# Graph attention layer on 8 cores: later loads of the residual, and TensorE's jobs in another order

### What is the reference?

```python
q = heads(x @ Wq + bq); k = heads(x @ Wk + bk); v = heads(x @ Wv + bv)   # 16 heads of 32
scores = einsum('bhqd,bhkd->bhqk', q, k) / sqrt(32)      # 64 x 64 for each graph and head
scores = where(adj[:, None] == 0, -inf, scores)
out = einsum('bhqk,bhkd->bhqd', softmax(scores), v)      # back to (b, 64, 512)
y = x + out @ Wo + bo
result = (y - mean(y)) / sqrt(var(y) + 1e-5)             # x is (128, 64, 512), float32
```

### Which lines change?

The SyncE list holds back the bias rows and the residual until scores 3 are done (scores_done 4); before, it waited only for the copy of bv to DRAM. TensorE's list and BANK_TURNS are permuted: scores 2 and 3 now follow scores 0 and 1 after k6 instead of k5, value projection 2 stands between scores 5 and attention 0, value projection 3 between attention 1 and scores 6, and output projection 5 comes after attention 7. The lists of ScalarE, VectorE, GpSimd and the stores are permuted to match. WARM_UP_COLS gives a name to the 256 columns that the warm-up had already. No operation is added or dropped.

```diff
@@ -217,10 +218,10 @@
 
 
         BANK_TURNS = [
-            [("q", 0), ("k", 4), ("q", 5), ("k", 7), ("v", 2), ("a", 1), ("o", 3), ("v", 7), ("o", 6), ("o", 8)],
-            [("q", 1), ("k", 5), ("q", 6), ("v", 1), ("o", 0), ("a", 1), ("o", 2), ("a", 2), ("o", 5), ("o", 7)],
-            [("q", 2), ("q", 4), ("k", 6), ("a", 0), ("v", 3), ("v", 5), ("a", 2), ("a", 3)],
-            [("q", 3), ("v", 0), ("q", 7), ("a", 0), ("o", 1), ("v", 4), ("v", 6), ("o", 4), ("a", 3)]]
+            [("q", 0), ("k", 4), ("k", 7), ("v", 1), ("v", 3), ("a", 1), ("o", 3), ("v", 7), ("o", 5)],
+            [("q", 1), ("k", 6), ("q", 5), ("v", 2), ("o", 0), ("a", 1), ("a", 2), ("o", 4), ("o", 6)],
+            [("q", 2), ("k", 5), ("v", 0), ("q", 7), ("a", 0), ("o", 1), ("v", 5), ("a", 2), ("a", 3), ("o", 7)],
+            [("q", 3), ("q", 4), ("q", 6), ("a", 0), ("v", 4), ("o", 2), ("v", 6), ("a", 3), ("o", 8)]]
 
         def banks_of(job):
             return [bank for bank, jobs in enumerate(BANK_TURNS) if job in jobs]
@@ -305,26 +306,27 @@
             for i in range(P // DH):
                 sp.dma_start(bv_line.ap().rearrange("(c i q) -> i c q", c=CH, q=DH)[i],
                              biasesT[i * DH + 2 * CH:i * DH + 3 * CH, :]).then_inc(bv_line_in, 16)
+            sp.wait_ge(scores_done, 4)
+            sp.wait_ge(bv_line_in, 16 * P // DH)
+            sp.dma_start(bv_rows[:], bv_line.ap().partition_broadcast(P)).then_inc(bv_in, 16)
             sp.dma_start(bo_rows[:], bo.partition_broadcast(P)).then_inc(bo_in, 16)
             for g in range(PAIRS // 2):
                 sp.dma_start(resid[:, g * 2:(g + 1) * 2, :],
                              x_v[g * 2 * P:(g + 1) * 2 * P, :].rearrange("(t p) d -> p t d", p=P)
                              ).then_inc(resid_in[g], 16)
-            sp.wait_ge(bv_line_in, 16 * P // DH)
-            sp.dma_start(bv_rows[:], bv_line.ap().partition_broadcast(P)).then_inc(bv_in, 16)
             sp.wait_ge(w_lo_ready["k"], CH)
             transpose_across(0)
             transpose_across(1)
             transpose_across(2)
             transpose_across(3)
-            store(0)
             transpose_across(4)
             transpose_across(5)
+            store(0)
+            transpose_across(6)
+            transpose_across(7)
             store(1)
             store(2)
-            transpose_across(6)
             store(3)
-            transpose_across(7)
             store(4)
             store(5)
             store(6)
@@ -375,38 +377,38 @@
             nc.gpsimd.memset(eps_col[:], EPS).then_inc(consts_ready, 1)
             nc.gpsimd.memset(biases[:, 3 * CH:], 0.0).then_inc(consts_ready, 1)
             pool.wait_ge(consts_ready, 3)
+            shift(0)
             add_output_bias(0)
+            shift(1)
             add_output_bias(1)
             add_output_bias(2)
+            shift(2)
+            divide(0)
+            shift(3)
+            divide(1)
             add_output_bias(3)
-            shift(0)
-            shift(1)
+            divide(2)
             add_output_bias(4)
-            divide(0)
-            divide(1)
             add_output_bias(5)
-            shift(2)
-            shift(3)
-            add_output_bias(6)
-            add_output_bias(7)
-            divide(2)
             divide(3)
             shift(4)
+            add_output_bias(6)
             shift(5)
             negate_mean(0)
+            divide(4)
             inverse_deviation(0)
-            divide(4)
+            divide(5)
             negate_mean(1)
-            divide(5)
-            inverse_deviation(1)
+            add_output_bias(7)
             shift(6)
             shift(7)
             negate_mean(2)
+            divide(6)
+            inverse_deviation(1)
             inverse_deviation(2)
             negate_mean(3)
-            divide(6)
+            divide(7)
             inverse_deviation(3)
-            divide(7)
             negate_mean(4)
             inverse_deviation(4)
             negate_mean(5)
@@ -505,71 +507,71 @@
...
-            k_to_sbuf(6)
-            exponential(2)
             q_to_sbuf(7)
             exponential(3)
-            k_to_sbuf(7)
-            copy_diagonal(2)
+            copy_diagonal(0)
+            copy_diagonal(1)
             attention_hi(0)
             attention_hi(1)
+            exponential(4)
+            copy_diagonal(2)
+            exponential(5)
+            sum_squares(0)
             copy_diagonal(3)
-            exponential(4)
-            sum_squares(0)
-            exponential(5)
-            normalise(0)
             sum_squares(1)
             attention_hi(2)
             attention_hi(3)
             copy_diagonal(4)
-            normalise(1)
+            exponential(6)
             copy_diagonal(5)
-            exponential(6)
+            exponential(7)
+            normalise(0)
             sum_squares(2)
-            exponential(7)
-            normalise(2)
+            attention_hi(4)
+            attention_hi(5)
             sum_squares(3)
-            attention_hi(4)
-            normalise(3)
-            attention_hi(5)
             copy_diagonal(6)
             copy_diagonal(7)
+            normalise(1)
+            normalise(2)
+            attention_hi(6)
+            normalise(3)
             sum_squares(4)
+            attention_hi(7)
+            sum_squares(5)
             normalise(4)
-            attention_hi(6)
-            sum_squares(5)
-            attention_hi(7)
-            normalise(5)
             bring_in_square_root()
...
@@ -695,85 +697,85 @@
...
-            find_max(3)
-            sum_rows(2)
             sum_rows(3)
-            transpose_blocks(2)
-            v_to_sbuf(1)
-            transpose_blocks(3)
             mask_scores(4)
             mask_scores(5)
             find_max(4)
             v_to_sbuf(2)
+            transpose_blocks(2)
             attention_lo(0)
+            find_max(5)
+            v_to_sbuf(3)
+            sum_rows(4)
+            transpose_blocks(3)
             attention_lo(1)
-            find_max(5)
+            mask_scores(6)
             add_residual(0)
-            mask_scores(6)
+            sum_rows(5)
             mask_scores(7)
-            sum_rows(4)
-            v_to_sbuf(3)
-            sum_rows(5)
             add_residual(1)
             transpose_blocks(4)
+            v_to_sbuf(4)
             find_max(6)
             attention_lo(2)
+            transpose_blocks(5)
             attention_lo(3)
-            transpose_blocks(5)
-            v_to_sbuf(4)
...
@@ -908,51 +910,51 @@
                     last.then_inc(projected, 1)
 
             for _ in range(WARM_UP):
-                nc.tensor.matmul(ps_r[:1, 0, :D // 2], nc.const_aps.tensor(0.0, [P, 1]),
-                                 nc.const_aps.tensor(0.0, [P, D // 2]), start=True, stop=True)
+                nc.tensor.matmul(ps_r[:1, 0, :WARM_UP_COLS], nc.const_aps.tensor(0.0, [P, 1]),
+                                 nc.const_aps.tensor(0.0, [P, WARM_UP_COLS]), start=True, stop=True)
             for c in range(CH - 1):
                 project_first("q", ps_r, c)
                 project_first("k", ps_s, c)
             finish_first("q", ps_r, q_done)
             finish_first("k", ps_s, k_done)
             project_k(4)
+            project_k(5)
             score(0)
             score(1)
-            project_k(5)
+            project_k(6)
             score(2)
             score(3)
             project_q(4)
+            project_k(7)
             project_v(0)
             project_q(5)
             project_q(6)
-            project_k(6)
             project_q(7)
-            project_k(7)
             project_v(1)
             score(4)
             score(5)
+            project_v(2)
             attend(0)
             attend(1)
-            project_v(2)
-            project_out(0)
+            project_v(3)
             score(6)
             score(7)
-            project_v(3)
+            project_out(0)
             project_out(1)
+            project_v(4)
             attend(2)
             attend(3)
-            project_v(4)
             project_v(5)
             project_out(2)
             project_out(3)
-            project_v(6)
             attend(4)
             attend(5)
+            project_v(6)
             project_v(7)
             project_out(4)
-            project_out(5)
             attend(6)
             attend(7)
+            project_out(5)
             project_out(6)
             project_out(7)
```

More of the change, by code:

```diff
@@ L35, in graph_attention_layernorm @@
     WARM_UP = 4
+    WARM_UP_COLS = 256
     HALF = D // 2
@@ L507, in _ @@
             split_hi(0, 2)
+            split_hi(0, 3)
+            split_hi(1, 0)
             weight_hi("k", 2)
-            split_hi(0, 3)
+            split_hi(1, 1)
             weight_hi("k", 3)
-            split_hi(1, 0)
-            split_hi(1, 1)
             split_hi(1, 2)
@@ L515, in _ @@
             weight_hi("v", 0)
+            q_to_sbuf(0)
```

(114 more changed lines are left out.)

### What did one profiled run look like?

How to read it: one execution, slowest core, us unless ns; L and a number is a source line. 1 busy time by engine, 2 the same in 40 slices (tenths; PEclk the granted TensorE clock), 3 DMA queues, 4 the chain that set the end, 5 groups by cost and what they waited for, 6 DMA issues and landing times.

```text
span 131.0 us, 3348 instructions; the slowest of 8 cores (122.2 to 131.0 us)
## 1 busy us (share of the span) xinstructions
PE 120.2 (92%) x1428; PEld 97.1 (74%) x1428; DVE 80.6 (62%) x113; ACT 66.3 (51%) x107; POOL 50.7 (39%) x59
## 2 busy tenths in 40 slices
PE   7699999999969999999993998999999999997950
PEld 2388888888848888888883786888888878876950
DVE  0539758559999789104669055888945665422462
ACT  3234446890220604994207940705992819936741
POOL 1000000008916989955500506356806593032130
PEclk9998888888888888888888578888888888888887
DMA  3899999999500002400002300020340022512204
GB/s 112 192 247 302 297 306 310 290 283 372 104 0 5 0 3 59 101 5 0 0 5 62 94 7 5 5 80 5 80 144 21 3 80 52 156 40 82 83 0 160
DMA packets 9183, 13.60 MB, mean 104 GB/s; under 512 B 1360, under 2 KB 3920, under 8 KB 9168
## 3 DMA queue, kind: packets, MB, share of 16 engines
q1 hardware_dynamic: 8736, 12.99, 34.3%
q10 hardware_dynamic: 432, 0.39, 0.9%
HBM read 9.18 MB, written 2.10 MB: 86 GB/s over the span
## 4 chain that ended last, share of the span: by engine, by line
PE 83%; DVE 8%; DMA 3%; issue 2%; ACT 1%; ACTq 0%
PE ps_r L795 13%; PE ps_r L797 12%; PE ps_r L796 12%; PE ps_r L903 7%; PE ps_r L904 6%; PE ps_r L907 6%; PE ps_r L886 5%; DVE wo_lo L586 4%; PE ps_s L867 4%; DMA w_stage<-in_Wq 3%; PE ps_r L805 3%; PE ps_s L813 2%; PE ps_s L809 2%; PE ps_r L813 2%; PE ps_r L809 2%
## 5 line engine op out<-in xcount | busy, mean ns | idle before, releaser
L339 POOL TENSOR_TENSOR x_raw<-x_raw,row_max 128x1024 f32<-128x1024 f32 x8 | 15.2, 1906 | 20.5 <-DVE row_max L636 20.5
L355 POOL TENSOR_TENSOR resid<-resid,bo_rows 128x512 f32<-128x512 f32 x8 | 11.5, 1453 | 29.2 <-DMA resid<-in_x 29.2
L461 ACT COPY w_stage<-w_stage 32x512 f32<-32x512 f32 x32 | 19.7, 615 | 5.8 <-PE ps_r L886 5.1
L346 POOL TENSOR_TENSOR x_raw<-x_raw,row_inv 128x1024 f32<-128x1024 f32 x8 | 15.2, 1906 | 6.8 <-DVE row_inv L642 6.8
L903 PE MATMUL ps_r<-wo_hi,oT_hi 128*128 128x512 f32 (+1 forms) x36 | 14.4, 407 | 0.8 <-ACT oT_hi L468 0.8
L640 DVE TENSOR_REDUCE row_sum<-x_raw 128x16 f32<-128x1024 f32 x8 | 9.7, 1213 | 8.6 <-ACT x_raw L451 8.6
L795 PE MATMUL ps_r<-wv_hi,x_hi 128*128 128x512 f32 x32 | 14.9, 465 | 0.0
L797 PE MATMUL ps_r<-wv_hi,x_lo 128*128 128x512 f32 x32 | 14.4, 449 | 0.0
L904 PE MATMUL ps_r<-wo_lo,oT_hi 128*128 128x512 f32 (+1 forms) x36 | 14.3, 404 | 0.0
L796 PE MATMUL ps_r<-wv_lo,x_hi 128*128 128x512 f32 x32 | 14.3, 447 | 0.0
L474 ACT ACTIVATE deviations_sq<-resid,minus_mean 128x512 f32<-128x512 f32 x7 | 5.1, 724 | 13.8 <-POOL minus_mean L360 13.8
(11 more groups left out here) (82 smaller groups left out, 243.4 us busy)
## 6 DMA issues: line engine op xcount, KB each, us to landing
resid<-in_x SPq DMA_DIRECT2D x4, 512.0 KB, 8.1
w_stage<-w_stage SPq DMA_DIRECT2D x32, 64.0 KB, 2.0
x_raw<-in_xT SPq DMA_DIRECT2D x7, 256.0 KB, 7.9
out<-resid SPq DMA_DIRECT2D x7, 256.0 KB, 2.3
w_stage<-in_Wk SPq DMA_DIRECT2D x4, 256.0 KB, 7.8
w_stage<-in_Wv SPq DMA_DIRECT2D x4, 256.0 KB, 9.2
x_raw<-in_Wo SPq DMA_DIRECT2D x4, 256.0 KB, 7.9
w_stage<-in_Wq SPq DMA_DIRECT2D x3, 256.0 KB, 8.1
```

The lines of the kernel that those rows point to most:

```text
L339: nc.gpsimd.tensor_tensor(scores[p % SB], scores[p % SB], row_max[:, p % SB, :].unsqueeze(2).to_broadcast([P, HEADS, NODES]), ALU.subtract ...
L346: nc.gpsimd.tensor_tensor(scores[p % SB], scores[p % SB], row_inv[:, p % SB, :].unsqueeze(2).to_broadcast([P, HEADS, NODES]), ALU.mult).th ...
L355: nc.gpsimd.tensor_tensor(resid[:, p, :], resid[:, p, :], bo_rows[:], ALU.add).then_inc(resid_biased, 1)
L461: nc.scalar.copy(probsT[p % 2][quadrant(b, h), h], blocksT[p % 2][quadrant(b, h), h]).then_inc(diag_copied, 1)
```

### What were the times without the change?

| | |
|---|---|
| Time before, 2 runs | 133.47 us (133.32 to 133.62) |
| The profiled execution | 132.79 us, span of its slowest core (core 2) 131.0 us |
| Spans of the cores 0 to 7 | 130.9, 129.2, 131.0, 128.1, 128.7, 128.8, 122.2, 123.1 us |
| Mean granted TensorE clock | 0.82 to 0.83 on cores 0 to 5, 0.97 on cores 6 and 7 |
| Busy, core 2 | TensorE matmul 120.2 (92%), VectorE 80.6, ScalarE 66.3, GpSimd 50.7 us |
| Chain that ended last | TensorE 83%, VectorE 8%, DMA 3% |
| Granted clock, core 2 | 0.81 from 68 to 72 us, 0.55 from 72 to 76 us, 0.81 from 76 to 80 us |

### What was expected?

TensorE was taken to bound the kernel, 92% busy, with only its idle time to win: -1.2, -2.0, -0.3 and -0.8, sum -4.3, with 0.6 added back, for 129.8 us, range 127.9 to 132.4.

### Did it help?

Run time went down by 7.6%.

The kernel after takes 130.91 us in the median (122.9 to 135.37, 13 runs), the kernel before 134.29 us (133.32 to 135.47, 10 runs). The comparison gives a ratio of 0.924, 95% interval 0.910 to 0.938. That number cannot be understood without one fact: it sets executions of the kernel after in which no core was held at a granted clock of 0.81 against executions of the kernel before, all of which took over 133 us.

The account below looks back on a forecast made before the run.

Parts of the forecast that it names:

- Scores 2 no longer wait for the mask: Scores 2 wait 1.22 us for the mask of scores 0 and 1; with the residual loaded later the wait goes: -1.2.
- The issue stop in attention 1: TensorE stops 1.97 us near the end of 256 small matmuls; a product between gives late instructions time: -2.0.
- strongest way to the other side: Issue stops return at attention 0 and scores 6, some 1.5 to 2 us each; time 132.5, no faster by 2%.
- The dip of the clock behind that stop: After the 1.97 us stop core 2 had granted clock 0.55 for some 4 us; other cores lacked it: 0.3 counted.
- Output 5 behind attention 7 hides the high part: Output 6 waits 0.77 us for attention 6's high part, plus some 0.4 us evicting latency; output 5 stands between: -0.8.
- The late residual: GpSimd stops for it between shifts 0 and 1; attentions 4 and 6 have few products to hide transpositions: 0.6 added back.

### Why was the prediction right or wrong?

Forecast were 129.8 us, range 127.9 to 132.4, 3.7 us less than before. Measured were 130.91 us in the median, which lies in the range, and a ratio of 0.924, a gain of 7.6% where the forecast was 2.8%. The median does not confirm the sum either, since it mixes executions at two clocks.

**The main cause of the measured 7.6%** is the granted clock of the executions that were compared, not the work saved in a core. The clock goes by pairs of cores (0 and 1, 2 and 3, and so on): both are held at a granted clock of about 0.81 or both stay near full clock, and none of the 110 executions with clocks on record split a pair. With at least one pair at 0.81 the kernel after takes 132.25 us in the median (7 executions), with none 124.4 (7 executions). The kernel before was over 133 us in all 10 of its executions; on another chip it too ran without a core at 0.81, in 8 of 11 executions, and took 124.7 us there. And one and the same kernel, the one after with its residual loaded early, measured 0.930 against before on one chip and 1.011 (0.996 to 1.026) on the other. At equal clock the whole change is worth 0.6 us on a core at 0.81 (129.45 against 130.0 us, 42 and 106 cores, standard errors 0.2) and nothing that can be seen on a core near full clock (120.66 against 120.4 us, 118 and 158 cores, standard error 0.14 each). The time of an execution is that of its slowest core and so also depends on how many pairs fell. Where at least one did, the kernel after was 2.0 us below the median of the kernel before in the first comparison (132.25 against 134.29 us) and 0.7 us less on one other chip (132.82 against 133.51 us).

The step of the prediction that failed first: it took idle time off the time before as if the granted clock of the slowest core stayed as it was. In its place the runs showed a clock that differs from execution to execution and from chip to chip, worth about 8 us (132.25 against 124.4 us). The second step that failed is a term put at nothing: the new early order of the other engines, which is priced below.

The Trainium skill (TensorE: Matmul & The Clock Gate, section Seeing it yourself) tells of a current limiter that takes a whole die to 13/16 of the clock, 0.8125, once a third core of it runs dense matmuls. The level agrees with the 0.81 of these traces.
**Does the change make the fall rarer?** That stays open. Every fall in a profile lies between 9 and 15 us, where only the early order differs, and there the change puts a break of 0.5 to 1.9 us into TensorE's work on six of the eight profiled cores. On one chip kernels with such a break had 1.05 of 4 pairs at 0.81 per execution against 1.94 without (20 and 17 executions), on a second 1.71 against 2.74 (14 and 19). Shuffled at random, differences as large come in under 1 of 100 cases on each. But much speaks against it. The grouping was made after the runs. The 1.05 becomes 1.42 without the kernel whose residual was loaded early, and that one differs from the kernel after only behind 20 us. On a third chip it is 0.64 against 0.27 the other way. The kernel after itself had the share of the kernel before where both ran on one chip (10 of 24 and 19 of 44 pairs), and a longer break by itself left at least one pair at 0.81 in five of six executions. Nor does the clock follow the break core by core: in the profile of the kernel after all four cores that fell had the break (0.68 to 1.93 us), and two of the four that kept their clock had none. A break lowers the odds at best, which is not shown; it does not decide.

**Where the expected 3.7 us at equal clock went**, step by step:

- *Scores 2 no longer wait for the mask, -1.2 us.* The mechanism was right: the low parts of Wo take 0.68 us each instead of 1.77 once GpSimd's additions have left, and the wait is gone. But in the profile before it existed on one core of the eight, the one that was read. On average over the six cores at 0.81 it was worth 0.2 us.
- *The issue stop in attention 1, where TensorE waits for nothing that the profile shows, -2.0 us.* Right in outcome. Before it was 1.4 to 2.5 us on all eight cores. With a product between the groups it is gone, and so is a second one in scores 7 (0.4 to 0.65 us on the cores at 0.81, about 1 us on the others), which the forecast had not counted. The one job moved, TensorE's added waits and the early lists, each tried in the kernel before, all left both stops in place; neither the early residual nor the job put back brought one back to these two places in the kernel after. So what removed them is TensorE's new order or the later lists of the other engines, which were not tried apart. That instructions arrive late, as the forecast took it, was not tried by itself. The forecast's strongest way to the other side, that such stops come back at attention 0 and scores 6, did not happen on the cores at 0.81; near full clock two cores show 0.6 to 0.7 us at attention 0. (Its arithmetic was off as well: two stops of 1.5 to 2 us on top of 129.8 us give 132.8 to 133.8, not 132.5.)
- *The dip of the clock behind that stop, -0.3 us.* It existed on one core of the six at 0.81, the one that was read: 0.50 from 73 to 76 us. On average it was worth next to nothing.
- *Output 5 behind attention 7 hides the high part, -0.8 us.* Right, 0.77 us are gone.
- *Early order of VectorE, counted as nothing.* This was the largest miss. The low part of Wk's first chunk now stands behind Wq's second chunk, which comes by DMA, and TensorE waits 0.7 to 1.9 us for it on the four cores at 0.81, 1.25 on average. Moved alone into the kernel before, this one job cost 1.7 us per core at 0.81 and nothing that can be seen near full clock (120.5 against 120.7 us); put back in the kernel after, it gave back 1.0 at 0.81. All early lists together, tried in the kernel before on another chip, cost 2.1 us near full clock.
- *The bank of k5, counted as nothing.* The product of Wk with pair 5 (k5) is written into the bank of ps_r that held the product of Wq with pair 2 (q2), and ScalarE now empties k4 ahead of q2: TensorE waits 1.35 us for it on every core.
- *The late residual, 0.6 us added back with attention 4 and 6 in mind.* At 0.81 attention 1 waits 0.3 to 0.6 us, so the size was about right and the place wrong. Near full clock TensorE reaches attentions 0 and 1 earlier, at 67 to 69 us, and they wait 2.1 to 2.8 us in all, because GpSimd stood about 7 us for the residual; attention 7, with the three products behind attention 5 that the forecast feared were too few, waits another 1.2 to 1.6 us.

The sum on a core at 0.81, by the traces of the two kernels: 1.9 + 0.5 + 0.8 + 0.2 = 3.4 us won, 1.25 + 1.35 + 0.4 = 3.0 us lost. That leaves 0.4, and 0.6 was measured. With the one VectorE job put back 1.65 us were won on one chip and 1.5 on another.

Near full clock the late residual also wins something: the kernel before stops for issue in scores 3 on both of its profiled cores there (3.2 and 2.4 us), the kernel after on none of its four. Loaded early again, the stop is back in scores 3 (1.4 to 2.6 us) and attentions 0 and 1 wait 0.7 to 1.0 us instead of 2.1 to 2.8; the cores take 120.66 us either way. What of the stop is due to the loads' traffic was not tried by itself.

### What carries over to other kernels?

On all eight cores first look at the granted clock of every core in every execution, and compare cores of equal clock: here 0.6 us of 130 was measured as 7.6%, and on a chip where the kernel before mostly kept its clock a close variant of the kernel after showed no gain (1.011, 0.996 to 1.026). A wait that is read on the slowest core may exist only there; take its mean over all cores before it enters a sum. Here 256 small matmuls in a row stopped for issue on all eight cores, and with a product of 12 large matmuls between their two halves the stop was gone; but each reordered list of the other engines has to be priced too, above all where a job now stands behind one that waits for a load.

### What did the runs show that was not expected?

- In eleven profiles a pair of cores fell to a granted clock of 0.81 between 9 and 15 us of the span or not at all, and did not come back before its last matmul. The kernel before had it in 31 of 44 pairs on one chip, 19 of 44 on another and 3 of 44 on a third.
- A core at 0.81 took 130.0 us, one near full clock 120.4: 8% more time for a clock 16% lower. In the kernel after a matmul of a product followed the last every 0.263 us on core 5 (0.81) and every 0.228 us on core 7 (1.00), while 128 small matmuls of the scores took the same time at both levels, 1.71 us on core 5 and 1.70 us on core 7:

```profile
74.91 1.70 PE L869 MATMUL ps_s<-kT,qT 32*64 32x64 f32 x128
```

- After some idle stretches TensorE was granted 0.50 (1.2 GHz) for about 3 us, after others not. In the kernel before with TensorE made to wait for the third low part of x, core 7 stood 3.91 us ahead of 13.58 us:

```profile
13.00:14.00 1.00, 0.42 (x1) 0.45 (x2) 1.00 (x3) 0.62 (x1) 0.00 (x0) 0.81 0.95 288
14.00:15.00 1.00, 1.00 (x4) 0.72 (x4) 0.69 (x2) 0.61 (x1) 0.00 (x0) 0.50 1.02 221
```

  The 0.81 of the first of these lines is a mean over full clock and 0.50, and not the level at which the pairs stay. In the kernel after with its residual early, core 1 stood 2.57 us at 10 to 12 us and was granted 1.00 throughout; in the kernel after, core 7 stood 1.87 us there and was granted 0.50 from 12 to 15 us.
